# Head attention's last batch: where the experts' constants are requested, and the order of statistics, gates and roundings

**Profiler page.** One profiled execution on the slowest core, in us unless ns is written; L12 is line 12 of the kernel. 1 busy time (PEld: TensorE's weight loads), 2 busy tenths in 40 slices (PEclk: granted clock), 3 DMA queues, 4 the chain that ended last, 5 costly groups with the idle time before them and its releaser, 6 DMA issues.

```text
span 1995.2 us, 47042 instructions
## 1 busy us (share of the span) xinstructions
PE 1744.8 (87%) x19832; PEld 1121.5 (56%) x19832; DVE 1043.6 (52%) x2651; ACT 1348.1 (68%) x1589; POOL 241.3 (12%) x155
## 2 busy tenths in 40 slices
PE   0547999999999559999999999999988899999998
PEld 0436999999999324454445444545444355555554
DVE  3996222222222533555555555555546777777773
ACT  0344444444444139999999999999988576766675
POOL 6343000000000400000000000000000122112222
PEclk9777999999999769999999999999998899999999
DMA  8001000000000023333333333333331000000000
GB/s 276 1 1 45 1 1 1 1 1 1 1 1 1 18 61 82 82 82 82 82 82 82 82 82 82 82 82 82 65 90 36 4 6 1 6 7 6 6 6 11
DMA packets 36213, 85.67 MB, mean 43 GB/s; under 512 B 10650, under 2 KB 23331, under 8 KB 35619
## 3 DMA queue, kind: packets, MB, share of 16 engines
q1 hardware_dynamic: 33954, 76.30, 16.2%
q0 software_dynamic: 2048, 6.36, 1.0%
HBM read 30.43 MB, written 2.10 MB: 16 GB/s over the span
## 4 chain that ended last, share of the span: by engine, by line
PE 24%; ACT 20%; issue 12%; DVE 8%; SPq 1%; DVEq 1%; DMA 0%; ACTq 0%; POOL 0%; POOLq 0%
ACT C_probs L1816 18%; PE C_ps_s L1125 6%; PE C_ps_s L1134 6%; DVE C_den_t L1968 3%; PE C_ps_o L1728 3%; PE C_ps_o L1150 2%; PE C_ps_s L1715 2%; PE C_ps_p L1115 2%; PE C_ps_p L1676 1%; PE C_ps_p L1669 1%; ACT D_hidden L1213 1%; DVEq L1931 1%; DVE D_gated L1350 1%; SPq L1605 1%; DVE C_o_t L1964 1%
## 5 line engine op out<-in xcount | busy, mean ns | idle before, releaser
L1816 ACT ACTIVATE C_probs<-C_ps_s 128x1024 f32<-128x1024 f32 x832 | 773.7, 1067 | 103.7 <-PE C_ps_s L1715 103.0
L1728 PE MATMUL C_ps_o<-C_probs,C_values 128*16 128x256 f32 x6656 | 443.1, 384 | 7.2 <-DVE C_o_t L1964 6.5
L1213 ACT ACTIVATE D_hidden<-C_ps_s,D_b_up 128x1024 f32<-128x1024 f32 x256 | 275.2, 1113 | 132.7 <-PE C_ps_s L1125 132.5
L746 ACT ACTIVATE B_hidden<-B_ps_h,B_b_up 128x512 f32<-128x512 f32 x288 | 191.2, 687 | 187.2 <-PE B_ps_h L675 186.8
L688 PE MATMUL B_ps_e<-B_w_down,B_hidden 128*128 128x128 f32 x2304 | 274.9, 276 | 0.0
L688 PEld LDWEIGHTS B_ps_e<-B_w_down,B_hidden 128*128 128x128 f32 x2304 | 269.9, 192 | 8.3
L1715 PE MATMUL C_ps_s<-C_queries,C_keys 32*128 32x256 f32 x3328 | 213.9, 331 | 53.3 <-ACT C_probs L1816 37.4
L1728 PEld LDWEIGHTS C_ps_o<-C_probs,C_values 128*16 128x16 f32 x6656 | 153.5, 96 | 148.9 <-ACT C_probs L1816 9.1
L1715 PEld LDWEIGHTS C_ps_s<-C_queries,C_keys 32*128 32x128 f32 x3328 | 128.6, 185 | 185.6 <-ACT C_probs L1816 122.3
L841 DVE SCALAR_TENSOR_TENSOR B_acc<-B_ps_e,B_gate,B_acc 128x128 f32<-128x128 f32 x224 | 63.1, 345 | 288.8 <-PE B_ps_e L688 288.8
L1125 PE MATMUL C_ps_s<-D_up_in,D_w_up_r 128*128 128x512 f32 x512 | 185.9, 444 | 2.0 <-ACT D_hidden L1213 2.0
(11 more groups left out here) (272 smaller groups left out, 2006.0 us busy)
## 6 DMA issues: line engine op xcount, KB each, us to landing
C_keys<-C_k_hi SPq DMA_DIRECT2D x128, 200.1 KB, 4.2
C_ctx_t<-ctx_t_dram SPq DMA_DIRECT2D x16, 800.5 KB, 4.4
C_keys<-C_k_lo SPq DMA_DIRECT2D x64, 200.1 KB, 4.1
C_queries<-C_q_hi SPq DMA_DIRECT2D x128, 32.0 KB, 2.3
B_w_up<-L_ffn_w_up_dram SPq DMA_DIRECT2D x1, 2304.0 KB
B_w_down<-L_ffn_w_down_dram SPq DMA_DIRECT2D x1, 2304.0 KB
C_queries<-C_q_lo SPq DMA_DIRECT2D x64, 32.0 KB, 2.3
C_queries<-C_blank SPq DMA_DIRECT2D x16, 128.0 KB, 2.6
```

The source lines that it names most:

```text
L746: nc.scalar.activation(hidden[:, e % HB, c, :], ps_h[c][:], ACT.Gelu, bias=b_up[:, u:u + 1]).then_inc(s_hid, 1)
L1213: nc.scalar.activation(hidden[:, u % RING, :, :], ps_u[u % 2][:], ACT.Gelu, bias=b_up[:, u % PAIRS:u % PAIRS + 1]).then_inc(s_hid, 1)
L1728: m = T.matmul(ps_o[32 * j:32 * j + 2 * DK, g % 2, :], values[:, parity, kt, g * HG + j, :], probs[:, slot(parity, 2 * step + j // 2), j % ...
L1816: nc.scalar.activation(probs[:, slot(parity, n)], ps_s[bank(parity, n)][:], ACT.Exp, scale=SCORE_SCALE1).then_inc(s_exp, 1)
```

**Timings so far.**

| what | value |
|---|---|
| time, median of 3 runs | 1998.49 us (1994.8 to 2002.79) |
| profiled execution, its own time | 1997.04 us |
| its span | 1995.2 us |
| its mean granted TensorE clock | 0.959 |
| TensorE busy | 1744.8 us (87%) |
| ScalarE busy | 1348.1 us (68%) |
| VectorE busy | 1043.6 us (52%) |
| ScalarE exponentials, line 1816 | 832 of 1067 ns, 773.7 us in sum |
| last batch, steps 0 to 25 | about 1484 to 1548 us of the span |
| first gelu of the last layer | 1550.12 us of the span |

**Task.**

```python
x = x + _L1_xattn_ref(_layernorm(x), ctx, ctx, ...)   # 16 batches of 256 queries, 1601 keys, 16 heads of 8
x = x + _L1_ffn_ref(_layernorm(x), ...)

def _L1_ffn_ref(x, Wm, bm, expert_emb, W1, b1, W2, b2, Wo, bo):
    h = x @ Wm + bm
    t = h.reshape(bs * L_ * H, HD)                     # H = 8 heads of HD = 16
    w = softmax(t @ expert_emb)                        # E = 16 experts
    topw, topi = jax.lax.top_k(w, 2)
    hmid = gelu(einsum('td,edi->tei', t, W1) + b1)
    eo = einsum('tei,eio->teo', hmid, W2) + b2
    comb = (take_along_axis(eo, topi[:, :, None], axis=1) * topw[:, :, None]).sum(axis=1)
    return comb.reshape(bs, L_, d) @ Wo + bo
```

**Change tried.** The constants are split into two requests. Those that lie over projection tiles are requested once the last batch's projections are done, ahead of the move of batch 14's sums; the placement matrices and `w_down`, over the values, still follow it. The first placement matrix gets a semaphore of its own. The statistics of the first 28 tiles go from the last batch's step 1 to step 22 of the batch before, and the normalization from step 2 to step 1. The jobs of the experts move by one or two steps, the split of the gates goes to step 20, and the roundings of the second placement matrix and of `w_up` go behind both gate jobs, to step 24.

```diff
@@ -903,6 +903,7 @@
 class Experts:
 
     load: object
+    load_over_values: object
     store: object
     on_tensor: object
     on_scalar: object
@@ -1011,6 +1012,7 @@
     ps_o = before.ps_o[:].rearrange("p a (i d) -> p (a i) d", d=D)
 
     s_w_first = sem("s_w_first")
+    s_w_place = sem("s_w_place")
     s_w = sem("s_w")
     s_const = sem("s_const")
     s_xn = sem("s_xn")
@@ -1065,13 +1067,15 @@
     def load(sp):
         for to, name in ((wm, "Wm"), (bm, "bm"), (emb, "emb")):
             sp.dma_start(to[:], io["L1_ffn_" + name]).then_inc(s_w_first, 16)
-        sp.dma_start(place_raw[:, 0, :], io["place_t"].rearrange("p a b c -> p (a b c)")).then_inc(s_w_first, 16)
-        for to, name in ((w_up, "w_up"), (part, "part"), (b_up, "b_up"), (w_down, "w_down"), (b_down, "b_down"),
-                         (wo, "wo")):
+        for to, name in ((w_up, "w_up"), (part, "part"), (b_up, "b_up"), (b_down, "b_down"), (wo, "wo")):
             sp.dma_start(to[:], io["L1_ffn_" + name]).then_inc(s_w, 16)
         sp.dma_start(bo[:], io["L1_ffn_bo"].partition_broadcast(P)).then_inc(s_w, 16)
         sp.dma_start(order[:], io["order1"].partition_broadcast(P)).then_inc(s_w, 16)
+
+    def load_over_values(sp):
+        sp.dma_start(place_raw[:, 0, :], io["place_t"].rearrange("p a b c -> p (a b c)")).then_inc(s_w_place, 16)
         sp.dma_start(place_raw[:, 1, :], io["place_g"].rearrange("p a b c -> p (a b c)")).then_inc(s_w, 16)
+        sp.dma_start(w_down[:], io["L1_ffn_w_down"]).then_inc(s_w, 16)
 
     def store(sp):
         out_rows = io["out"].rearrange("(t p) d -> p t d", p=P)
@@ -1080,7 +1084,7 @@
             sp.dma_start(out_rows[:, bass.ds(k * BT, BT), :],
                          x_sb[:, bass.ds(k * BT, BT), :]).then_inc(s_out, 16)
         sp.wait_ge(s_out, 16 * BLOCKS)
-    W_FIRST, W_ALL = 16 * 4, 16 * 9
+    W_FIRST, W_ALL = 16 * 3, 16 * 9
     ORDERED = [PREPARE[u] for u in sorted(PREPARE)]
     BEFORE_CHOICE = ORDERED.index(("turn_gate", 0))
 
@@ -1249,7 +1253,10 @@
         V = nc.vector
 
         def round_places(which):
-            dve.wait_ge(*((s_w_first, W_FIRST), (s_w, W_ALL))[which])
+            if which == 0:
+                dve.wait_ge(s_w_place, 16)
+            else:
+                dve.wait_ge(s_w, W_ALL)
             to = (place_t, place_g)[which][:].rearrange("p a b c -> p (a b c)")
             V.tensor_copy(to, place_raw[:, which, :]).then_inc(s_place, 1)
 
@@ -1410,7 +1417,7 @@
 
         return OnVector(statistics, normalize, prepare, choose, split_gates, split_weights, all_blocks)
 
-    return Experts(load, store, on_tensor, on_scalar, on_gpsimd, on_vector, s_job_done, BEFORE_CHOICE)
+    return Experts(load, load_over_values, store, on_tensor, on_scalar, on_gpsimd, on_vector, s_job_done, BEFORE_CHOICE)
 
 
 def head_attention(nc, io, x_sb, ident, norm, norm_after, loads):
@@ -1535,10 +1542,11 @@
         FIN_AFTER = sum(1 for u in JOB_AT if u < min(FIN_AT))
         ADD_AT = 20
 
-        EXPERTS_AT = {3: 0, 4: 1, 5: 2, 6: 3, 7: 4, 8: 5, 9: 6, 21: 7, 22: 8}
-        EXPONENT_AT = 14
-        CHOOSE_IN_LAST = {10: range(0, 3), 11: range(3, 6), 15: range(6, 8), 16: range(8, 10), 17: range(10, 12),
-                          18: range(12, 14), 19: range(14, 16)}
+        STATISTICS_AT = 22
+        EXPERTS_AT = {4: 0, 5: 1, 6: 2, 7: 3, 8: 4, 9: 5, 11: 6, 22: 7, 23: 8}
+        EXPONENT_AT = 16
+        CHOOSE_IN_LAST = {11: range(0, 3), 12: range(3, 5), 13: range(5, 6), 15: range(6, 9), 16: range(9, 11),
+                          17: range(11, 13), 18: range(13, 15), 19: range(15, 16)}
         LAST_INVERT_AT = {4: 0, 5: 1, 7: 2, 8: 3}
         LAST_FIN_AT = {10: 0, 11: 1, 12: 2, 13: 3}
         LAST_ADD_AT = 14
@@ -1630,8 +1638,10 @@
                     place(2 * i + 1, 1, i, True)
                 place(BATCH - 2, 0, BATCH // 2 - 1, False)
                 place(BATCH - 1, 1, BATCH // 2 - 1, False)
+                sp.wait_ge(s_job_done, NJ * BATCH)
+                experts.load(sp)
                 move_sums(BATCH - 2, 0)
-                experts.load(sp)
+                experts.load_over_values(sp)
                 move_sums(BATCH - 1, 1)
                 experts.store(sp)
 
@@ -1984,14 +1994,13 @@
                 def beside(n):
 
                     if n == 1:
-                        dve_experts.statistics(0, TILES - 2 * QT)
-                    elif n == 2:
                         dve_experts.normalize(0)
                     if n in EXPERTS_AT:
-                        if EXPERTS_AT[n] == experts.before_choice:
-                            dve_experts.split_gates(0, 0)
-                            dve_experts.split_weights()
                         dve_experts.prepare(EXPERTS_AT[n])
+                    if n == ADD_AT:
+                        dve_experts.split_gates(0, 0)
+                    if n == STEPS - 2:
+                        dve_experts.split_weights()
                     for step in CHOOSE_IN_LAST.get(n, ()):
                         dve_experts.choose(0, step)
 
@@ -2015,6 +2024,8 @@
                             maxima(k + 1, 1 - parity, turn + parity, PREPARED)
                         if n in INVERT_AT and not first:
                             invert(k - 1, INVERT_AT[n])
+                        if k == BATCH - 2 and n == STATISTICS_AT:
+                            dve_experts.statistics(0, TILES - 2 * QT)
                         if last:
                             beside(n)
```

**Effect.** Change in run time: -0.22%.

| what | before | after |
|---|---|---|
| time, median of 20 runs each | 1995.7 us (1991.08 to 2003.96) | 1992.36 us (1987.2 to 1994.9) |
| ratio of the times | | 0.9978, 95% interval 0.9968 to 0.9988 |
| profiled execution: its time, its span | 1997.04, 1995.2 us | 1993.29, 1991.4 us |
| mean granted clock | 0.959 | 0.958 |

The change makes the kernel 0.22% faster, some 4 us (2.4 to 6.4 by the interval; the two medians differ by 3.3). 1988.3 us was forecast, in a range of 1984.5 to 1994.

A forecast was written before the change was run, and what follows sets the result against it. ScalarE's exponentials were taken to set the pace, about 1.85 us per step of two, with TensorE late twice in the last batch. 7.6 + 4.4 - 1.7 = 10.3 us off 1998.5 gave 1988.3 us, range 1984.5 to 1994.

The forecast's parts named there:

- The first stop: Steps 3 to 11 of the last batch: constants requested some 7 us earlier, about 20 us instead of 27.6, 7.6 us saved.
- The gates ahead of the roundings: Step 22 to the first gelu: both gate transposes ahead of VectorE's roundings, 9.7 us instead of 14.15, 4.4 us saved.
- the step that failed: After the last scores: roundings end about 1.6 us later, mostly under ScalarE's remaining exponentials and table load.
- The copy of the sums: Step 15: TensorE's wait for VectorE's copy grows from 0.80 to about 2.4 us, 1.7 us given back.
- the way to a slower kernel: Batch 14's statistics delay its last projection, step 15's wait drops the clock: 6 us each, near 2000 us; chance of slower 0.03.
- The statistics in batch 14: End of batch 14: the moved statistics might hold its last projection past the batch's end, at 6 us.

**Why the time fell by 4 us where 10 were forecast.**

The main cause of the gain is the earlier request of the constants. With the requests moved alone the kernel took 1993.92 us, ratio 0.9973 (0.9960 to 0.9986) to the kernel before, and inside the trace the stretch from step 3 of the last batch to the third gelu fell from 64.25 to 57.05 us. Of these 7.2 us, 5.9 lie in steps 3 to 11, where the constants are waited for; the other 1.3 lie between step 22 and the first gelu, behind a stop that the requests leave as it was. The whole change brought it to 57.79 us, and the timed ratio to 0.9978 (0.9968 to 0.9988), the same within the intervals. So everything else in the change, taken together, gave nothing that can be measured: it gained 1.9 us more in steps 3 to 11 and 4.4 us at the gates, and lost 4.1 us at the copy of the sums and 1.6 us behind the first gelu.

The time of 1992.36 us lies within the forecast range, but the gain does not come up to the forecast one. The forecast was 10.3 us off a start of 1998.49 us, the median of three runs; over 20 runs the kernel before took 1995.7 us. With that start, the same forecast gain and the same width the range would have ended at 1991.2 us, below the measured time. That the time fell within the range is owed to the high start. The outcome, within 0.5% of the kernel before, had been given a chance of 0.45, against 0.52 for a larger gain.

**The first stop: right.** It was said that constants requested some 7 us earlier would let the experts' first transpose run without its 4.94 us wait and keep the clock up, for about 20 us in steps 3 to 11 where 27.6 were spent. Measured: 19.78 us at clock 1.00. TensorE found the constants there, and the 0.9 us wait for the rounded placement matrix stayed, as said (0.88 us). The Trainium skill, page "DMA: Bandwidth & Descriptors", section "Rules for kernel authors", advises to issue a DMA early, compute, and wait on its semaphore late; by that rule, the trace agrees, 4.94 us of wait went to none. The requests account for 5.9 of the 7.8 us; with them alone the transpose still waited 1.87 us for the normalized rows. The other 1.9 us came with the earlier statistics and with the jobs one step later, which no run takes apart.

**The gates ahead of the roundings: right up to the first gelu, and the step that failed lies just behind it.** Step 22 to the first gelu was put at 9.7 us and took 9.79, against 14.15. But the prediction called the roundings' end, 1.6 us after the last scores, mostly hidden under ScalarE's exponentials and table load, and carried no term for it. They ended at 1543.84 us, 2.8 us after the last scores (1541.05), and the end is hidden from the first gelu only. Before the change both first up-projections were done by the time ScalarE had loaded its table, and the first three gelus took 3.40 us from first to third; after it TensorE stands 1.91 us ahead of the first up-projection, and they take 5.03 us. The third gelu comes 5.8 us after the start of the first up-projection in both kernels, so it takes the stop in full. That is 1.63 us lost. With 0.68 us of the roundings moved away the stop fell by 0.61 us and so did the distance from step 22 to the third gelu. With the gates and roundings moved alone, 4.4 us were won at the gates; behind the stop the clock fell, 3.0 us were lost by the third gelu and 0.8 after it, the whole trace was 1.2 us shorter, and the timed ratio was 1.0002 (0.9987 to 1.0016).

**The copy of the sums: the right wait, its price too small.** The prediction said that TensorE would wait 2.4 us instead of 0.80 at step 15 for VectorE, which has six choice steps and two reciprocals to do between the last placement, now two steps later, and that copy; it charged 1.7 us. The wait was 3.23 us, and the two sets of matmuls behind it ran at half speed (1.91 instead of 1.06 us each): steps 12 to 21 took 23.19 instead of 19.09 us, 4.1 lost. Of these, 2.4 us are the longer wait, 0.8 more than the 1.6 between the forecast wait and the old one, and the other 1.7 go with the low clock (0.85 in the stretch). Most of those 0.8 us have a cause that the forecast left out: one of the choice steps ahead of the copy, an operation with two inputs in SBUF, ran beside GpSimd's product of the sums and took 1.33 us instead of 0.69. In the last batch of all six traces the choice step that starts while such a product runs takes 1.32 or 1.33 us, and the reductions and reciprocals beside one don't get longer. A falling clock behind this stop was named, but only in the way to a slower kernel, at 6 us. With three of the choice steps put behind the copy, the wait was 0.68 us, the clock stayed at 1.00, these steps took 18.36 us, and the kernel took 1990.5 us, ratio 0.9964 (0.9950 to 0.9978). There GpSimd's first product ran beside reciprocals, which stayed at 1.7 us each.

**The statistics in batch 14: right that they cost nothing there.** They do hold the last projection, until 1485.51 us, but step 0 of the last batch begins only at 1486.52, as paced by ScalarE. They also hold back the requests, to 1485.53 us; that is still 6.4 us ahead of step 3 (1491.92), where before they came 1.3 us behind it.

**The sum.** Forecast: 7.6 + 4.4 - 1.7 = 10.3 us. Measured in the same stretches: 7.83 + 4.36 - 4.10 - 1.63 = 6.46 us, and the 441.7 us behind the third gelu are the same to 0.01 us. So 2.4 of the 3.8 us missing come from the copy's wait and the clock behind it, 1.6 from the roundings' stop, and the rest (0.2) goes the other way. The timed difference is 2.4 to 6.4 us, and the 6.46 lie just past its far end. All the comparisons use one trace of the kernel before, in which the half-clock stretch at the gates took 14.15 us; with only the requests moved, the same stop and the same work behind it took 12.87 us. A typical execution of the kernel before may thus be about 1 us shorter there, which would close part of the gap; with one trace of each kernel this is not shown.

**What to carry to other kernels.**

VectorE did its work here in the order of the program: the copy of the sums began only when the choice steps and reciprocals ahead of it were done, and TensorE waited 3.23 us for it. So work moved to a later place must be counted against the next thing that another engine waits for from the same queue, here one copy out of PSUM; putting three pieces of slack work behind that copy took 4.8 us off the stretch, though the timed runs don't resolve what was left of it at the end. A stop of the tensor engine is priced with what runs behind it, once at full and once at half clock. VectorE's time is counted with what GpSimd does beside it, as one operation here took 1.33 us instead of 0.69. And a wait that seems hidden from an engine's next instruction has to be followed two or three instructions further, here to the third gelu.

**What the hardware showed that was not expected.**

The same stop of 1.91 us ahead of the first up-projection, after the same work of step 25, left the clock at full speed in the changed kernel (the weighing behind the first up-projection took 1.06 us) and was followed by slow matmuls in two others: 1.57 and 1.60 us for the weighings where the three choice steps stand later, and 1.13, then 1.91 us where only the gates and roundings are moved. The granted clock over the 12 us from the first up-projection on was 1.00 in the first and 0.72 in both others. From the first to the third gelu it took 5.03 us against 6.57 and 6.43. The Trainium skill, page "TensorE: Matmul & The Clock Gate", section "What's actually happening", says that the activity monitor's window runs free of the program, so that the point of the transition varies from run to run. The three traces agree with that, but as they are of three kernels, one execution each, they don't show that it is the phase and not the work ahead.
